# Two slots of weighing matmuls in one piece, an up projection on either side of a slot's end, and one instruction for two neighbouring banks

### What does this kernel compute?

```python
def attention(x, Wq, Wk, Wv, norm_w, Wo, bo, dw):      # 8 heads of 16, each split in two maps of 8
    scores = einsum('bqhif,bkhif->ibhqk', q, k) * 8 ** -0.5
    atts = softmax(scores, axis=-1)
    o = einsum('bhqk,bkhe->bqhe', atts[0] - dw * atts[1], v)
    return ((o * rms(o) * norm_w).reshape(b, s, 128) @ Wo.T + bo) * (1.0 - dw)

def ffn(x, Wg, Ws1, Ws3, Ws2, We1, We3, We2):
    vals, idx = top_k(sigmoid(x @ Wg), 2)              # weights: vals / vals.sum()
    shared = silu(x @ Ws1) * (x @ Ws3) @ Ws2
    routed = sum over the two experts of weight * (silu(x @ We1[e]) * (x @ We3[e])) @ We2[e]
    return (shared + routed) / 3

xn = layernorm(x)
return x + attention(xn) + ffn(xn)
```

### Which lines change?

`probs` has room for 12 tiles in place of 8. The banks S and ST become two tensors of two banks each; one `reduce_max` and one exponential read two banks at a time, and `score_max` and `score_exp` wait once for each pair, for the reader of the pair before (in the steady part, where S and ST have one pair each). `weigh` runs at every other slot, for two slots at once. All tiles start at even slots; `up` runs side 0 behind k = 3 of its slot and side 1 behind k = 1 of the next. Routed tiles start at slot 38 in place of 43, two shared tiles come last, and four scatters of tokens in place of three are issued in a slot. The other small work goes behind k = 3 of even and k = 1 of odd slots. The gate operations work in place in `hid`, so `tb` and `ub` are gone.

```diff
@@ -43,7 +43,7 @@
     LN_EPS, RMS_EPS = 1e-5, 2.0 ** -23
-    VW, NP = 32, 8
+    VW, NP = 32, 12
     TOK = 256
@@ -54,16 +54,16 @@
     LEAD = 11
-    SH_AT = [10 + 2 * i for i in range(SH_TILES)]
-    RT_AT = [43 + 71 * r // (RT_TILES - 1) for r in range(RT_TILES)]
-    TILE_AT = SH_AT + RT_AT
+    RT_AT = [38 + 2 * r for r in range(RT_TILES)]
+    SH_AT = [at for at in range(10, SLOTS, 2) if at not in RT_AT][:SH_TILES]
+    TILE_AT = sorted(SH_AT + RT_AT)
     LOAD_Y0 = RT_AT[-1] + 5
     FILL0, FILLS, FILL_ROWS = 2, 13, 6
-    RING4 = 4 * (SLOTS - LEAD)
+    RING2 = 2 * (SLOTS - LEAD)
     W = D + 1
@@ -77,10 +77,16 @@
     def routed(j):
-        return j - SH_TILES if j is not None and j >= SH_TILES else None
+        return RT_AT.index(TILE_AT[j]) if j is not None and TILE_AT[j] in RT_AT else None
     def shared(j):
-        return j if j is not None and j < SH_TILES else None
+        return SH_AT.index(TILE_AT[j]) if j is not None and TILE_AT[j] in SH_AT else None
+
+    def tile_of(r):
+        return TILE_AT.index(RT_AT[r])
+
+    def rest(slot):
+        return 3 if slot >= 0 and slot % 2 == 0 else 1
@@ -144,8 +150,6 @@
         xsT = [sb(f"xsT{i}", [P, TOK]) for i in range(2)]
-        tb = [sb(f"tb{i}", [P, FC, TOK]) for i in range(2)]
-        ub = [sb(f"ub{i}", [P, FC, TOK]) for i in range(2)]
         hid = [sb(f"hid{i}", [P, FC, TOK]) for i in range(2)]
@@ -173,16 +177,17 @@
-        S = [pb(f"S{i}") for i in range(2)]
-        ST = [pb(f"ST{i}") for i in range(2)]
+        SS = ctx.enter_context(nc.psum_tensor("SS", [P, 2, SEQ], f32))
+        TT = ctx.enter_context(nc.psum_tensor("TT", [P, 2, SEQ], f32))
+        S, ST = [[pair[:, i, :] for i in range(2)] for pair in (SS, TT)]
         O = pb("O")
-        def st_bank(n):
-            return ST[n % 2] if n < RING4 or n % 4 < 2 else S[n % 2]
-
-        def s_bank(n):
-            return S[n % 2] if n >= 4 * LEAD or n % 4 < 2 else ST[n % 2]
+        def st_pair(m):
+            return TT if m < RING2 or m % 2 == 0 else SS
+
+        def s_pair(m):
+            return SS if m >= 2 * LEAD or m % 2 == 0 else TT
@@ -260,7 +265,7 @@
                 if r >= NW:
-                    sp.wait_ge(s_y, SH_TILES + r - NW + 1)
+                    sp.wait_ge(s_y, tile_of(r - NW) + 1)
                 sp.dma_start(wrt[r % NW][:, :], wexp[bass.ds(e, 1), :, :].rearrange("e p f -> (e p) f")).then_inc(s_wl[r % NW], 16)
@@ -317,7 +322,7 @@
                     lay_half(b + 1, 1)
-                if s == 9 and 1 <= b + 2 < BATCH:
+                if s == 11 and 1 <= b + 2 < BATCH:
                     if b >= 0:
@@ -488,9 +493,9 @@
                 if slot >= SCAT0:
-                    for i in range(3):
+                    for i in range(4):
                         if scat < TOPK * NT:
-                            gp.wait_ge(s_mx, 4 * (slot + LEAD) + 1 + i)
+                            gp.wait_ge(s_mx, 2 * (slot + LEAD) + 1 + i // 2)
                             scatter(scat)
@@ -563,27 +568,27 @@
                 if r >= 2:
-                    act.wait_ge(s_h3, SH_TILES + r - 1)
+                    act.wait_ge(s_h3, tile_of(r - 2) + 1)
                 A(xsT[r % 2][:, :], F[0][:, 0:TOK], ACT.Copy).then_inc(s_xtc, 1)
                 if j >= 2:
-                    act.wait_ge(s_u, j - 1)
-                A(tb[j % 2][:, :, :].rearrange("p c t -> p (c t)"), F[0][:, :], ACT.Tanh, scale=0.5).then_inc(s_th, 1)
+                    act.wait_ge(s_y, j - 1)
+                A(hid[j % 2][:, :, :].rearrange("p c t -> p (c t)"), F[0][:, :], ACT.Tanh, scale=0.5).then_inc(s_th, 1)
             def copy_y(r):
-                act.wait_ge(s_y, SH_TILES + r + 1)
+                act.wait_ge(s_y, tile_of(r) + 1)
                 if r >= 2:
-            def exp_tile(slot, k):
-                n = 4 * slot + k
-                act.wait_ge(s_st, n + 1)
-                if n >= NP:
-                    act.wait_ge(s_av, slot - 1)
-                A(probs[:, n % NP, :], st_bank(n)[:, :], ACT.Exp, scale=SCALE).then_inc(s_p, 1)
+            def exp_pair(slot, i):
+                m = 2 * slot + i
+                act.wait_ge(s_st, 2 * m + 2)
+                if 2 * m >= NP:
+                    act.wait_ge(s_av, slot - 2)
+                A(probs[:, 2 * m % NP:2 * m % NP + 2, :], st_pair(m)[:, :, :], ACT.Exp, scale=SCALE).then_inc(s_p, 1)
@@ -616,9 +621,9 @@
                 for k in range(4):
-                    if 0 <= slot < SLOTS:
-                        exp_tile(slot, k)
-                    if k == 1:
+                    if 0 <= slot < SLOTS and k % 2 == 0:
+                        exp_pair(slot, k // 2)
+                    if k == rest(slot):
                         if s % 4 == 0 and slot >= 4 and slot <= SLOTS:
@@ -631,23 +636,24 @@
                             copy_m(2 * (b + 1))
-                        if s == 7 and 1 <= b + 2 < BATCH:
-                            copy_q(b + 2)
-                        if s == 8 and 1 <= b + 2 < BATCH:
-                            copy_k(b + 2)
-                        if s == 10 and 0 <= b + 1 < BATCH:
-                            copy_v(b + 1)
                         x = norm_at(slot - 2)
                             copy_xT(x)
-                        r = routed(tile_at(slot))
+                        if s == 8 and 1 <= b + 2 < BATCH:
+                            copy_q(b + 2)
+                        if s == 10 and 1 <= b + 2 < BATCH:
+                            copy_k(b + 2)
+                        if s == 12 and 0 <= b + 1 < BATCH:
+                            copy_v(b + 1)
+                    if k == 1 and slot == PREFIX_AT:
+                        copy_prefix()
+                    if k == 3:
+                        r = routed(tile_at(slot + 1))
                         if r is not None:
                             copy_xsT(r)
-                        if slot == PREFIX_AT:
-                            copy_prefix()
@@ -741,20 +747,19 @@
-            def row_max(slot, k):
-                n = 4 * slot + k
+            def row_max(slot, i):
+                m = 2 * slot + i
                 q, hf = slot % QUADS, slot // 8 % 2
-                dve.wait_ge(s_s, n + 1)
-                if slot % 8 == 0 and k == 0 and slot >= 16:
+                dve.wait_ge(s_s, 2 * m + 2)
+                if slot % 8 == 0 and i == 0 and slot >= 16:
                     dve.wait_ge(s_ms, 3 * (slot // 8 - 1))
-                V.reduce_max(rowmax[hf][:, 1 - k % 2, q // 2 % HC, (2 * q + k // 2) % QT:(2 * q + k // 2) % QT + 1],
-                             s_bank(n)[:, :], AX).then_inc(s_mx, 1)
+                V.reduce_max(rowmax[hf][:, :, q // 2 % HC, (2 * q + i) % QT], s_pair(m)[:, :, :], AX).then_inc(s_mx, 1)
                 if i == 0:
-                    dve.wait_ge(s_mx, 32 * (n + 1))
+                    dve.wait_ge(s_mx, 16 * (n + 1))
                     if n >= 2:
@@ -767,19 +772,15 @@
                 dve.wait_ge(s_th, j + 1)
-                if j >= 2:
-                    dve.wait_ge(s_hid, j - 1)
-                V.scalar_tensor_tensor(out=ub[j % 2][:, :, :].rearrange("p c t -> p (c t)"),
-                                       in0=tb[j % 2][:, :, :].rearrange("p c t -> p (c t)"), scalar=1.0, in1=F[0][:, :],
+                V.scalar_tensor_tensor(out=hid[j % 2][:, :, :].rearrange("p c t -> p (c t)"),
+                                       in0=hid[j % 2][:, :, :].rearrange("p c t -> p (c t)"), scalar=1.0, in1=F[0][:, :],
                                        op0=ALU.add, op1=ALU.mult).then_inc(s_u, 1)
                 dve.wait_ge(s_h3, j + 1)
-                if j >= 2:
-                    dve.wait_ge(s_y, j - 1)
                 V.tensor_tensor(hid[j % 2][:, :, :].rearrange("p c t -> p (c t)"), F[1][:, :],
-                                ub[j % 2][:, :, :].rearrange("p c t -> p (c t)"), ALU.mult).then_inc(s_hid, 1)
+                                hid[j % 2][:, :, :].rearrange("p c t -> p (c t)"), ALU.mult).then_inc(s_hid, 1)
@@ -860,8 +861,8 @@
                 for k in range(4):
-                    if slot + LEAD < SLOTS:
-                        row_max(slot + LEAD, k)
+                    if slot + LEAD < SLOTS and k % 2 == 0:
+                        row_max(slot + LEAD, k // 2)
                     for n in range(R_STEPS):
@@ -882,15 +883,15 @@
                             inverse(b, (s - 5) // 4)
-                        if s == 7 and 1 <= b + 2 < BATCH:
+                    if k == 3:
+                        if s == 8 and 1 <= b + 2 < BATCH:
                             residue_q(b + 2)
-                        if s == 8 and 1 <= b + 2 < BATCH:
+                        if s == 10 and 1 <= b + 2 < BATCH:
                             residue_k(b + 2)
                             add_proj(b - 1, b == BATCH)
-                    if k == 3:
                         if slot in COMBINE_AT:
@@ -984,12 +985,14 @@
                     pe.wait_ge(s_lay[hf], 16 * 8 * (b + 1))
-                if n >= 4 * LEAD + 2:
```

(58 more changed lines are left out.)

### What does the profiler show before the change?

How to read it: one execution, slowest core, us unless ns; L and a number is a source line. 1 busy time by engine, 2 the same in 40 slices (tenths; PEclk the granted TensorE clock), 3 DMA queues, 4 the chain that set the end, 5 groups by cost and what they waited for, 6 DMA issues and landing times.

```text
span 692.7 us, 11161 instructions
## 1 busy us (share of the span) xinstructions
PE 631.3 (91%) x3570; PEld 331.7 (48%) x3570; DVE 479.6 (69%) x1025; ACT 401.4 (58%) x782; POOL 243.6 (35%) x328
## 2 busy tenths in 40 slices
PE   6798989999898999999999989999999989999894
PEld 5244535554454554555455454545545554555321
DVE  5797856787576777667767766767666667667275
ACT  3004654555555555666666656666666756666782
POOL 7304540256566662034323222323223223323211
PEclk9556986999999999999999999999999999999997
DMA  4718249021222214143151424324252413220192
GB/s 110 202 42 154 25 120 127 3 67 42 71 65 73 68 39 147 50 116 104 55 149 56 136 71 113 103 75 115 72 137 73 140 48 100 57 75 14 55 259 66
DMA packets 54754, 62.26 MB, mean 90 GB/s; under 512 B 7048, under 2 KB 38792, under 8 KB 54696
## 3 DMA queue, kind: packets, MB, share of 16 engines
q1 hardware_dynamic: 49832, 51.68, 28.6%
q0 software_dynamic: 4544, 9.35, 4.1%
q10 hardware_dynamic: 320, 0.52, 0.3%
HBM read 27.50 MB, written 16.59 MB: 64 GB/s over the span
## 4 chain that ended last, share of the span: by engine, by line
PE 69%; DVE 16%; issue 7%; ACT 2%; another core or an unknown queue 1%; DMA 1%; POOL 1%; SPq 1%; DVEq 0%; ACTq 0%
PE F L1059 15%; PE O L1025 14%; PE ST L1011 13%; PE F L1071 8%; DVE rowmax L750 6%; PE S L992 6%; DVE hid L781 3%; DVE ub L772 3%; PE F L926 2%; PE F L931 2%; PE F L963 1%; PE ST L992 1%; PE F L1043 1%; PE F L922 1%
## 5 line engine op out<-in xcount | busy, mean ns | idle before, releaser
L750 DVE TENSOR_REDUCE rowmax<-S 128x1 f32<-128x512 f32 x490 | 323.8, 682 | 169.3 <-PE S L992 155.2
L586 ACT ACTIVATE probs<-ST 128x512 f32<-128x512 f32 x490 | 266.3, 595 | 87.9 <-PE ST L1011 73.0
L992 PE MATMUL S<-kop,qop 62*128 62x512 f32 x490 | 200.3, 481 | 9.6 <-DVE rowmax L750 4.2
L1011 PE MATMUL ST<-qop,kop 64*128 64x512 f32 x490 | 184.4, 455 | 11.0 <-ACT probs L586 7.9
L1025 PE MATMUL O<-probs,vop 128*32 128x512 f32 x1024 | 150.2, 620 | 0.1
L421 POOL DMA_INDIRECT yt<-ysb,xst x78 | 76.6, 982 | 124.0 <-DMA yt<-ysb,xst 110.5
L1011 PEld LDWEIGHTS ST<-qop,kop 64*128 64x128 f32 x490 | 74.9, 189 | 82.5 <-issue 37.9
L992 PEld LDWEIGHTS S<-kop,qop 62*128 62x128 f32 x490 | 81.7, 193 | 29.5 <-DVE rowmax L750 21.6
L380 POOL TENSOR_SCALAR o_inv<-o_inv,ndw 128x8 f32<-128x8 f32 x32 | 10.2, 320 | 204.0 <-DVE o_inv L796 203.8
L1059 PE MATMUL F<-xsT,wrt_all 128*128 128x256 f32 x312 | 76.6, 388 | 2.2 <-ACT xsT L567 1.2
L410 POOL DMA_INDIRECT xs<-xn,slot_i x64 | 62.1, 971 | 36.5 <-DVE rowmax L750 22.1
(11 more groups left out here) (141 smaller groups left out, 556.2 us busy)
## 6 DMA issues: line engine op xcount, KB each, us to landing
wrt_all<-in_wexp SPq DMA_DIRECT2D x39, 384.0 KB
qop<-qparts SPq DMA_DIRECT2D x64, 128.0 KB
kop<-kparts SPq DMA_DIRECT2D x60, 128.0 KB
xs<-xst SPq DMA_DIRECT2D x13, 387.0 KB, 10.1
xst<-xs SPq DMA_DIRECT2D x39, 129.0 KB
base<-in_x SPq DMA_DIRECT2D x8, 256.0 KB, 4.5
xn<-yt SPq DMA_DIRECT2D x8, 256.0 KB, 4.7
out_x<-base SPq DMA_DIRECT2D x8, 256.0 KB, 3.2
```

The lines of the kernel that those rows point to most:

```text
L586: A(probs[:, n % NP, :], st_bank(n)[:, :], ACT.Exp, scale=SCALE).then_inc(s_p, 1)
L750: V.reduce_max(rowmax[hf][:, 1 - k % 2, q // 2 % HC, (2 * q + k // 2) % QT:(2 * q + k // 2) % QT + 1], s_bank(n)[:, :], AX).then_inc(s_mx, 1)
L992: mm(s_bank(n)[:, :], qop[b % 2][at:at + TERMS, c, t * P:(t + 1) * P], kop[b % 2][at:at + TERMS, c, :], start=True, stop=True, tile_positi ...
L1011: mm(st_bank(n)[:, :], kop[b % 2][at:at + BAND, c, t * P:(t + 1) * P], qop[b % 2][at:at + BAND, c, :], start=True, stop=True, tile_positio ...
```

### What were the times without the change?

| what | value |
|---|---|
| median of 3 runs | 691.96 us (691.85 to 696.75) |
| the profiled execution: its own time / its span | 694.62 us / 692.7 us |
| TensorE (PE) busy | 631.3 us, 91% of the span |
| VectorE (DVE) busy | 479.6 us, 69% |
| ScalarE (ACT) busy | 401.4 us, 58% |
| GpSimd (POOL) busy | 243.6 us, 35% |
| mean granted clock of TensorE | 0.942 of full speed |
| share of the chain of waits that ended last | PE 69%, DVE 16%, issue 7% |

### What happened to the run time?

Run time went up by 2.2%.

The changed kernel takes 707.5 us (median of 10 runs; 691.9 us before, 10 runs). The ratio is 1.0221, with a 95% interval of 1.0184 to 1.0259: slower by 2.2%, where 684 us was forecast. One of the ten runs after, of 1047.71 us, was a slow one, and the ratios here compare fast runs with fast runs.

The account below looks back on a forecast made before the run. TensorE was taken to bound the steady part, with VectorE's work counting in the lead-in. Savings of 13 + 4 + 20 us against 29 us added gave 8 us less, about 684 us, between 666 and 702.

Parts of the forecast that it names:

- The strongest way to the other side: Nearly every half-slot: lost double buffering stalls another 0.1 us over 250 half-slots, giving 709 us; chance of slower 0.20.
- Gaps too short to hide a pair: Half an up projection alone cannot cover a bank pair's reduction: 0.4 us in about 5 of 16 gaps, near 13 us added.
- The gate operations holding the down projection: Half-slot with both gate operations: next pair's maximum and down projection late by about 0.3 us for 55 tiles, 16 us added.
- Idle time taken back: TensorE's present idle times, about 1.5 us in 50 and more elsewhere, fall as every gap has work: perhaps 20 us saved.
- Weighing in one piece: Weighing two slots together pays the column groups' staggered start and end once: about 0.2 us, 64 joints, about 13 us saved.
- The lead-in: Before the first slot, where TensorE waits for VectorE: one maximum over two banks saves 3 to 4 us over 22 pairs.

### Why was the prediction wrong?

The main cause of the slowdown is one number on GpSimd: the change raises the token scatters from three to four in a slot. Put into the kernel before alone, this makes it 2.06% slower (0.9 to 3.22%), as much as the whole change (2.21%, 1.84 to 2.59%). With the routed tiles started four slots later, the changed kernel took 712.21 us with four scatters in a slot and 690.97 us with three.

**The step that failed: the sum had no term for the scatters.** The forecast summed TensorE's savings and the waits of TensorE on VectorE and ScalarE, and gave GpSimd no row, though the raised count stood in the diff. The trace before had the price. A scatter is busy for 971 ns, and the timeline has one every 1.27 us when they follow each other (both of the kernel before):

```profile
L410 POOL DMA_INDIRECT xs<-xn,slot_i x64 | 62.1, 971 | 36.5 <-DVE rowmax L750 22.1
```

```profile
219.33 0.96 POOL L410 DMA_INDIRECT xs<-xn,slot_i  x1 [0.30 <-issue]
220.60 0.96 POOL L410 DMA_INDIRECT xs<-xn,slot_i  x1 [0.31 <-issue]
```

Four make 5.1 us, and GpSimd's other work came to 6.9 us in the 16 slots from 20 to 36, another 0.43 us a slot. A slot lasted 84.4 / 16 = 5.28 us there, so four do not fit, and the scatters run in long trains. That much could have been forecast. The size could not be: GpSimd's own list running late cost nothing that shows, as no wait of TensorE, ScalarE or VectorE in these slots is put down to GpSimd. What hurts is that, near the end of a train, TensorE's increments are recorded up to 6.8 us after their matmuls started, instead of 0.4 to 0.5 us. In slots 20 to 36 TensorE was idle for 19.1 us (8.0 before), and the clock, granted at half after such waits, made the same matmuls 7.4 us longer: 18.5 us in all. The trace before had such waits in short (6.3 us of ScalarE's time in this stretch, 20.8 after), and the forecast did not look at them. That more scatters in a slot cost this is shown by the runs; that the late increments are the way is read from the traces, and what makes them late is open.

**The strongest way to the other side had about the right time, 709 us, for the wrong reason.** It said that the lost double buffering would stall nearly every half-slot by another 0.1 us, over 250 half-slots; that the total nearly matched the measured 707.5 us is luck. In slots 40 to 112, where pairs of banks are used throughout, the changed kernel is 8.3 us faster. Its waits of TensorE there are, whole:

```profile
PE F L1077 <- DVE hid L782: 10.4, 35, 0.4
PE TT L1016 <- ACT probs L591: 4.4, 13, 0.4
PE F L1077 <- issue: 0.3, 1, 0.3
```

The longest waits of the kernel before in the same slots:

```profile
PE F L1071 <- DVE hid L781: 5.4, 25, 0.3
PE F L1071 <- DVE base L818: 3.2, 2, 1.6
PE F L1071 <- DVE kparts L677: 2.4, 2, 1.2
PE S L992 <- DVE rowmax L750: 1.4, 2, 0.7
PE F L1071 <- DVE qparts L673: 1.2, 1, 1.2
```

**Gaps too short to hide a pair: right in kind, too dear.** About 0.4 us in five gaps of a batch, 13 us in all, was forecast. (Over the eight batch entries these figures make 16 us.) The second line after is that wait: 13 of at most 0.4 us, 4.4 us over the four and a half batch entries of these slots; at that rate the eight would have 8 us. No wait for VectorE's maximum is left in these slots.

**The gate operations holding the down projection: right in kind, too dear.** 0.3 us for each of 55 tiles, 16 us, was forecast. The first line after shows 35 waits, 10.4 us; the kernel before had 5.4 us of this kind in the same slots, so 5 us are new.

**Idle time taken back: right in kind.** Perhaps 20 us of TensorE's idle time were to be taken back. In the same slots the kernel before waited 6.8 us for the projection's addition and the residues of q and k. Those lines are gone. With the new waits set against it, TensorE was idle there for 15.7 us instead of 18.4.

**Weighing in one piece: right in kind, somewhat too dear.** 0.2 us for each of 64 joints, 13 us, was forecast. The timelines, before and then after, have a piece and the matmuls behind it:

```profile
404.01 1.06 PE L1025 MATMUL O<-probs,vop 128*32 128x512 f32 x8
405.01 1.16 PE L979 MATMUL F<-woT,nT 128*128 128x128 f32 x8
```

```profile
408.52 1.92 PE L1031 MATMUL O<-probs,vop 128*32 128x512 f32 x16
410.38 0.49 PE L1016 MATMUL TT<-qop,kop 64*128 64x512 f32 x1
```

By the durations, whose ends are modelled, a joint saves 2 x 1.06 - 1.92 = 0.20 us. From the start of a piece to the start of the next matmul it is 1.00 us for eight and 1.85 us for sixteen, in nearly every piece of these slots, so a joint saved 0.15 us, about 10 us over 64.

**The lead-in: too much.** 3 to 4 us were to be saved by the merged maxima ahead of the first slot; slot 0 starts at 54.0 us instead of 55.0.

**What the total came to without the scatters.** All stretches but slots 20 to 36 together are 9.1 us shorter than before, 2.8 us of loss behind slot 112 counted in; the forecast was 8 us shorter. That the two are so close is in part luck, as nearly every term came out smaller than forecast, the savings and the waits alike. It is also a subtraction between two profiled executions and not a run: with three scatters and later tiles the measured kernel took 690.97 us, the same as before, since it gave 6.9 us back at the end.

### What carries over to other kernels?

Give every engine whose list a change touches a line in the sum, the idle one too: issue interval times count and the engine's other work against the length of the stage, here 4 x 1.27 + 0.43 us against 5.28. When a change loses time, mark both traces by the same piece of work (a slot) before explaining anything; here the table of stretches alone spoke against the most plausible story, which would have shown in all slots. A release that the profile cannot name, in a stage with indirect DMAs, is a cost to be priced and not noise.

### What did the runs show of the hardware?

Back-to-back indirect DMAs of GpSimd (128 rows of 516 bytes, one every 1.27 us) go with late semaphore increments of TensorE. At the end of a train of ten, seven increments were recorded within 0.3 us, up to 6.8 us after their matmuls had started, against 0.4 to 0.5 us elsewhere. An increment of VectorE's in the middle of the same train was not held: a maximum ended at 212.96 us and its increment is recorded at 212.97. The mean rate need not change for it to cost: six scatters in every other slot instead of three in each made the kernel 1.2% slower (0.7 to 1.7%). The scatters of routed results, each of which starts only after the one before has landed, show nothing of the kind between 280 and 630 us. What holds the increments is not shown by any run here. That the longest waits end 0.2 to 1.3 us after the last packet of a scatter, and 1.5 to 2.3 us after GpSimd has finished it, points to the data of the scatters more than to GpSimd's own work on them, but no run changed the one without the other. Whether the recording of the trace has a part in it is open too, since every run here was recorded.
